# Exponential-map slices and logarithm steps placed at other steps of a fused attention and expert kernel

## The edit

Both sums of squares of the exponential map run in the slots of the squares (step 10 of the next batch's 64) where the second was at step 20 or later; the factors and what follows wait for step 24 of the batch where it was 20; the time and the adds for step 41 where it was 34. GpSimd starts `norms` at step 16 (was 14) and `time_parts` at step 34 (was 25). The time and the adds of a batch, which stood ahead of `projection(2 * b + 4)`, now stand behind it. For the logarithm of the later batches, the `Ln` of ScalarE moves from step 22 to 26, VectorE's last parts from 24 to 27, and the first scaling from 26 to 28.

```diff
@@ -452,9 +452,9 @@
                         pool.wait_ge(s["qkss_ready"], hb + 1)
                         pool_root(lambda ins: ins.then_inc(s["q0_ready"], 1), qss[hb % 2][:], qss[hb % 2][:], 1.0 + EPS)
                 for b in range(B - 1):
-                    if st == BSTEPS * (b + 1) + 14:
+                    if st == BSTEPS * (b + 1) + 16:
                         norms(b)
-                    if st == BSTEPS * (b + 1) + 25:
+                    if st == BSTEPS * (b + 1) + 34:
                         time_parts(b)
                 if st in Y_AT:
                     store(Y_AT.index(st))
@@ -513,7 +513,7 @@
                     act.wait_ge(s["gu_psum"], n + 1)
                     A(th[0:m, n % 2, :], bank(GU_BANK + n % 2)[0:m, 0:ST], ACT.Tanh, scale=0.5
                       ).then_inc(s["tanh_done"], 1)
-                if st == 22:
+                if st == 26:
                     act.wait_ge(s["log_ready"], 1)
                     A(number("ln", JT, NT), number("a", JT, NT), ACT.Ln).then_inc(s["ln_ready"], 1)
                 if st == 24:
@@ -847,28 +847,26 @@
                 for h in halves:
                     square(*h)
                     yield at
-                for sem_name, h in ((None, halves[0]), ("norm2_ready", halves[1])):
-                    if sem_name:
-                        sum_squares(lambda ins: ins.then_inc(s["norm2_ready"], 1), *h)
-                    else:
-                        sum_squares(L, *h)
-                    yield at + 10
+                sum_squares(L, *halves[0])
+                yield at
+                sum_squares(lambda ins: ins.then_inc(s["norm2_ready"], 1), *halves[1])
+                yield at + 14
                 dve.wait_ge(s["factors"], b + 1)
                 divide({n: number(n)[:, t0:t1] for n in col})
                 for h in halves:
-                    yield at + 10
+                    yield at + 14
                     scale(*h)
-                    yield at + 10
+                    yield at + 14
                     clip(*h)
                     square(*h)
-                    yield at + 10
+                    yield at + 14
                     sum_squares(L, *h)
                 dve.sem_inc(s["fss_ready"], 1)
-                yield at + 24
+                yield at + 31
                 dve.wait_ge(s["x0_ready"], b + 1)
                 set_time(t0, t1)
                 for h in halves:
-                    yield at + 24
+                    yield at + 31
                     add_attention(*h)
 
             adds = [0]
@@ -956,14 +954,14 @@
                 yield RANK_AT
                 for _ in place_tokens():
                     yield RANK_AT
-                yield 24
+                yield 27
                 dve.wait_ge(s["log_ready"], 1)
                 C = {n: number(n)[:, JT:NT] for n in col}
                 link(V.tensor_scalar(C["dne"], C["dn"], EPS, None, ALU.add))
                 link(V.reciprocal(C["rec"], C["dne"]))
                 dve.wait_ge(s["ln_ready"], 2)
                 log_map_last(C)
-                yield 26
+                yield 28
                 scale_v(2)
                 yield 31
                 expert_weights()
@@ -974,16 +972,16 @@
                 for b in range(B - 1):
                     first, at = exp_map(b), BSTEPS * (b + 1)
                     for slice_at in first:
-                        if slice_at == at + 34:
+                        if slice_at > at + QKV_AT[0]:
                             break
                         yield slice_at
                     if b < B - 2:
                         yield at + QKV_AT[0] + 1
                         scale_v(2 * b + 4)
+                        yield from projection(2 * b + 4)
                     yield slice_at
                     yield from first
                     if b < B - 2:
-                        yield from projection(2 * b + 4)
                         yield at + QKV_AT[1] + 1
                         scale_v(2 * b + 5)
                         yield from projection(2 * b + 5)
```

## The program it belongs to

```python
xn = _layernorm(x, axis=-1)
x = x + attn(xn, Wq, Wk, Wv, Wo) + ffn(xn, w_router, w_gate, w_up, w_down)

# attn
v = _log_map(mu, xn)                       # d * direc / (dn + EPS), d = arccosh(...)
q, k, vv = proj_h(v @ Wq.T), proj_h(v @ Wk.T), v @ Wv.T
at = softmax((-q0 * k0 + q[1:] . k[1:]) / dh ** 0.5)
out = at @ vv
return _project(_exp_map(mu, out @ Wo.T))

def _exp_map(x, v):
    vx = _inner(v, x)[..., None]
    v_tan = v + vx * x
    v_ns = jnp.maximum(_inner(v_tan, v_tan), 0.0)
    v_n = jnp.minimum(jnp.sqrt(v_ns + EPS)[..., None], 5.0)
    res = jnp.cosh(v_n) * x + jnp.sinh(v_n) * v_tan / (v_n + EPS)
    return _project(res)

def _project(x):
    sp = jnp.clip(x[..., 1:], -8.0, 8.0)
    x0 = jnp.sqrt(1.0 + jnp.sum(sp ** 2, axis=-1, keepdims=True) + EPS)
    return jnp.concatenate([x0, sp], axis=-1)
```

## Baseline

| | |
|---|---|
| time, median of 3 runs | 844.11 us (839.61 to 844.21) |
| profiled execution | 844.08 us, its span 842.3 us |
| TensorE matmul busy | 722.3 us (86%) |
| VectorE busy | 480.9 us (57%) |
| ScalarE busy | 543.0 us (64%) |
| GpSimd busy | 272.2 us (32%) |
| chain that ended last, by engine | PE 67%, DVE 16%, ACT 6%, POOL 6% |

### One profiled run, no edit

How to read it: one execution, slowest core, us unless ns; L and a number is a source line. 1 busy time by engine, 2 the same in 40 slices (tenths; PEclk the granted TensorE clock), 3 DMA queues, 4 the chain that set the end, 5 groups by cost and what they waited for, 6 DMA issues and landing times.

```text
span 842.3 us, 13410 instructions
## 1 busy us (share of the span) xinstructions
PE 722.3 (86%) x4932; PEld 334.0 (40%) x4932; DVE 480.9 (57%) x1281; ACT 543.0 (64%) x660; POOL 272.2 (32%) x544
## 2 busy tenths in 40 slices
PE   1799979999998599999999949998999994987981
PEld 0344322323444254544554524454454552432221
DVE  6653445443564567776556546766675654622847
ACT  2546788788776367657667717675677673685980
POOL 1160677772012534415112153352512106410000
PEclk9788989999999699999999959999999996997995
DMA  6300011113011112212212202211212210104100
GB/s 221 136 1 2 1 35 51 48 51 118 1 43 64 51 46 73 79 40 78 66 53 73 66 19 74 76 60 57 65 55 76 78 50 25 37 27 175 75 1 25
DMA packets 20017, 49.99 MB, mean 59 GB/s; under 512 B 4300, under 2 KB 9555, under 8 KB 19952
## 3 DMA queue, kind: packets, MB, share of 16 engines
q1 hardware_dynamic: 14976, 40.42, 14.6%
q0 software_dynamic: 4544, 8.44, 2.9%
q10 hardware_dynamic: 432, 0.27, 0.1%
HBM read 33.43 MB, written 16.59 MB: 59 GB/s over the span
## 4 chain that ended last, share of the span: by engine, by line
PE 67%; DVE 16%; ACT 6%; POOL 6%; issue 3%; DMA 1%; POOLq 0%; SPq 0%; DVEq 0%
PE ps L1160 22%; PE ps L1149 11%; PE ps L1178 11%; PE ps L1125 8%; ACT ex L504 5%; PE ps L1065 5%; PE ps L1114 4%; PE ps L1100 3%; POOL rtmp_pool L241 1%; PE ps L1138 1%; DVE qst L631 1%; DVE qkT L626 1%; DVE sq L816 1%; POOL c_a L241 1%; POOL rtmp_pool L242 1%
## 5 line engine op out<-in xcount | busy, mean ns | idle before, releaser
L504 ACT ACTIVATE ex<-ps 128x1024 f32<-128x1024 f32 x512 | 494.1, 1022 | 255.7 <-PE ps L1149 252.2
L1160 PE MATMUL ps<-ex,vaug 128*9 128x512 f32 x2048 | 279.1, 618 | 1.3 <-DVE osb L897 0.6
L1149 PE MATMUL ps<-qst,kst 32*128 32x512 f32 x1024 | 176.4, 512 | 13.9 <-ACT ex L504 10.8
L1149 PEld LDWEIGHTS ps<-qst,kst 32*128 32x128 f32 x1024 | 71.4, 188 | 219.7 <-ACT ex L504 184.4
L426 POOL DMA_INDIRECT expert_out<-ys_s,y_at x78 | 80.3, 1029 | 225.5 <-DVE ys_s L641 206.6
L1114 PE MATMUL ps<-qkT,pick 32*128 32x512 f32 x128 | 48.3, 458 | 41.6 <-DVE xs_lo L636 34.8
L1125 PE MATMUL ps<-w_ex,hT 128*128 128x128 f32 (+1 forms) x468 | 66.6, 295 | 14.5 <-DVE attn L650 6.8
L1178 PE MATMUL ps<-xs_hi,w_hi 128*128 128x256 f32 (+1 forms) x234 | 77.1, 329 | 1.7 <-DVE hT L915 1.7
L406 POOL DMA_INDIRECT expert_in<-xn_rows,slot x64 | 63.3, 989 | 21.3 <-issue 18.9
L1125 PEld LDWEIGHTS ps<-w_ex,hT 128*128 128x128 f32 (+1 forms) x468 | 58.8, 201 | 28.4 <-DVE attn L650 12.8
L1178 PE MATMUL ps<-xs_hi,w_lo 128*128 128x256 f32 (+1 forms) x234 | 65.8, 281 | 0.0
(11 more groups left out here) (208 smaller groups left out, 694.1 us busy)
## 6 DMA issues: line engine op xcount, KB each, us to landing
w_ex<-wpack SPq DMA_DIRECT2D x39, 544.0 KB, 3.6
xs_s<-expert_in SPq DMA_DIRECT2D x39, 129.0 KB, 3.8
expert_in<-w_ex SPq DMA_DIRECT2D x9, 512.0 KB, 7.0
x_all<-x SPq DMA_DIRECT2D x4, 512.0 KB, 3.9
xn_rows<-expert_out SPq DMA_DIRECT2D x4, 512.0 KB, 6.9
v_all<-expert_out SPq DMA_DIRECT2D x4, 512.0 KB, 7.6
out<-x_all SPq DMA_DIRECT2D x4, 512.0 KB, 2.6
expert_out<-ys_s,y_at POOLq DMA_INDIRECT x78, 3.2
```

The costliest lines, as they stand in the source:

```text
L504: A(ex[:, st % 2, 2 * hp:2 * hp + 2, :], ps[:, 2 * hp:2 * hp + 2, :], ACT.Exp, scale=DH ** -0.5, bias=SHIFT).then_inc(s["exp_done"], 1)
L1149: last = M(ps[:, h, :], kst[n % 2][rows, kb * P:(kb + 1) * P], qst[n % 2][rows, qh * QH:(qh + 1) * QH], start=True, stop=True)
L1160: last = M(bank(O_BANK)[32 * h:32 * h + VA, :], vaug[:, n // GB % 2, kb, at:at + VA], ex[:, st % 2, h, :], start=(kb == 0), stop=(kb == JT ...
```

## On the chip

The edit saved 5.6% of the run time.

The kernel after the change took 795.64 us (median of four runs, 794.62 to 797.14) beside 844.16 us for the kernel before (four runs as well): a ratio of 0.944, 95% interval 0.940 to 0.947, or 48.5 us less. The forecast was 803 us, so the gain came out larger than the 41 us expected.

A forecast was written before the change was run, and what follows sets the result against it. The prediction took TensorE to bound the kernel as long as VectorE feeds it, which the exponential map's wait for GpSimd breaks. It summed 844 - 45 + 4 = 803 us, range 793 to 816.

The forecast's parts named there:

- the 41 us expected: Whole kernel: 45 us gained over three batches less 4 us of allowances, from 844 to 803 us.
- The price of one stall: Exponential map, per batch: 11.5 us of idle TensorE plus about 3.5 us of clock and restart, in all 15 us.
- the clock's share: TensorE from 266 to 308 us: 1.3 us at 0.72 and 3.7 us at 0.85, about 3.5 of 5 us counted.
- the wait would vanish wholly: VectorE's wait for GpSimd's root and series, 36.1 us over three batches, should vanish in all three.
- The eight steps between GpSimd's start and the request: Steps 16 to 24 of the batch: about 23 to 26 us for a GpSimd chain of 14 us.
- 3 us for later queries and keys: GpSimd's time parts directly before its squares for the next queries: 3 us allowed as cost, VectorE's wait being 1.1 us.
- The 1 us for the scaling: Scaling pushed closer to its transposes: 1 us allowed as cost.
- The later logarithm steps: Logarithm of later batches: no term of its own; moved slices were said to fill idle VectorE time.
- three give 45 us: Exponential maps of three batches: 15 us gained in each, 45 us as the whole gain.
- The strongest way to be slower: Projection steps: VectorE waits of 4 us or more in several places, first stall moved to a 12 us wait; about 856 us.

## Review

### Why the prediction was right, and where its sum fell short

The main cause of the measured 48.5 us is the one that was forecast. VectorE asked for the factors of the exponential map right after it had handed over the second sum of squares, and GpSimd's chain of root and series takes 13.3 us in the trace before and 14.05 us after the change. VectorE stood still for 12 us in each of three batches, 36.1 us in all, with the reads of PSUM that TensorE needs behind it in its queue. With the second sum moved ahead alone, everything else as before, these waits vanished and the kernel went from 843.0 to 800.2 us. With that one sum put back in the changed kernel, 14.9 us of the wait came back and the time rose from 795.6 to 809.7 us.

The stall of the first batch in the kernel before, in the timeline of VectorE and then of GpSimd (start us, us, engine, line, operation; in brackets the idle time before it and what ended it):

```profile
265.13 0.67 DVE L819 TENSOR_REDUCE c_ss<-sq 128x4 f32<-128x508 f32 x1
...
266.73 0.42 DVE L915 SCALAR_TENSOR_TENSOR hT<-ga,ps 128x256 f32<-128x256 f32 x1
279.20 0.20 DVE L837 RECIPROCAL c_rec<-c_dne 128x8 f32<-128x8 f32 x1 [12.05 <-POOL c_dne L437]
...
280.36 0.42 DVE L912 SCALAR_TENSOR_TENSOR ga<-th,ps 128x256 f32<-128x256 f32 x1
```

```profile
265.89 0.26 POOL L434 TENSOR_SCALAR c_q<-c_ss 128x8 f32<-128x8 f32 x1 [20.93 <-DVE c_ss L819]
...
278.93 0.23 POOL L437 TENSOR_SCALAR c_dne<-c_z 128x8 f32<-128x8 f32 x1
```

By the Trainium skill, page "PSUM — Partial Sum Buffer", section "Engine vs sequencer instructions", the queues of ScalarE, VectorE and GpSimd are strict FIFO. The trace agrees: in the 12.05 us ahead of the reciprocal at 279.20 us VectorE ran nothing, though an expert gate stood behind it whose input ScalarE had finished at 268.15 us; it started at 280.36 us.

Point by point:

- The price of one stall was forecast as 15 us (11.5 us of idle TensorE and 3.5 us of clock and restart). Between VectorE's copies of steps 81 and 89 of the 256, the stretch that holds the stall, the kernel after took 14.97 us less: 11.88 us of idle time and 3.09 us of the same 170 matmuls at a granted clock of 1.00 where it was 0.78. It was the same in the other two batches (14.99 and 15.03 us).
- The idle share of that price was read from the trace, but the clock's share was in part luck. The prediction counted 1.3 us for matmuls that ran "at 0.72" from 266 to 282 us and 3.7 us for those at 0.85 from 282 to 308 us, and then took 3.5 us of these 5 without a working. In finer windows of the trace before (window and its length in us; busy us and instructions of PE, PEld, DVE, ACT and POOL; TensorE clock; DMA share, GB/s), all 34 matmuls of the first window ran at 1.00. The lower clock was granted while TensorE stood idle, and only the matmuls from 282 to 290 us, 7.07 us busy, paid for it:

```profile
266.00:270.00 4.00, 4.00 (x34) 2.13 (x34) 1.11 (x3) 3.91 (x5) 2.91 (x14) 1.00 0.03 12
270.00:274.00 4.00, 0.50 (x8) 0.00 (x0) 0.00 (x0) 0.45 (x2) 2.89 (x14) 0.87 0.00 0
274.00:282.00 8.00, 0.00 (x0) 0.00 (x0) 2.63 (x8) 0.00 (x0) 5.71 (x20) 0.50 0.02 7
282.00:290.00 8.00, 7.07 (x31) 3.89 (x31) 6.14 (x15) 1.94 (x2) 2.77 (x4) 0.50 0.12 38
290.00:298.00 8.00, 8.00 (x64) 3.99 (x60) 5.12 (x13) 6.63 (x9) 5.78 (x19) 1.00 0.25 91
```

- That the wait would vanish wholly was right. GpSimd was done at 271.07 us and VectorE asked at 277.76 us, 6.7 us to spare. The eight steps between GpSimd's start and the request were put at 23 to 26 us and took 20.7 us (257.02 to 277.76), so there was less to spare than forecast.
- The forecast allowed 3 us for later queries and keys, as GpSimd now makes its time parts right ahead of their squares. This was not used: VectorE's waits for those results were 1.1 us before and after.
- The 1 us for the scaling that now stands closer to its transposes was too small for what moved there. In the eight steps behind the factors TensorE waits 0.6 us for the scaled values and 0.6 us more for the attention reads. Those eight steps took 1.15 us longer in two batches and 0.5 us longer in the third, 2.8 us in all.
- The later logarithm steps were taken to cost nothing. In the trace the stretch around them (steps 17 to 33) is 1.5 us longer; with those steps put back in the changed kernel it was 41.6 us instead of 43.3, though for the whole kernel the difference of 1.9 us is within the intervals.
- The step that fell short is the sum of the gains: "three give 45 us" was taken as all there is. It left out a fourth stall. The first slice of the expert sums follows the last add of the third exponential map without a yield, so it ran near step 228 and waited 8.5 us for expert rows that were still being loaded. The change moved the adds seven steps later and took the slice with them behind the load. The line of this wait stood in the trace before, and the order of the queue in the code; neither entered the sum. With that slice alone held back to step 238 in the kernel before, the time fell from 843.0 to 835.7 us and the stretch of steps 225 to 233 from 25.8 to 18.2 us.

By the traces: 45.0 us for the three stalls and 7.9 us at the end, less 2.8 us of late VectorE work, 1.5 us around the logarithm and 1.5 us of clock that this one trace had in another place, make 47.1 us, beside the 46.9 us between the spans. That 803 us came within 8 us of the measured time is helped by luck: the 3 us allowed for GpSimd were not needed where they were put, and about as much was lost around the logarithm and to the clock, where nothing had been allowed.

The strongest way to be slower that the prediction named, new waits of VectorE in the projection steps and a stall that only moves, did not come: no wait of VectorE for GpSimd is longer than 0.6 us after the change. Most of the gain (42.8 of 48.5 us when tried alone) comes from moving one instruction, the second sum. With it in place, what was moved besides it brings 0.5 us a batch in one stretch and costs 1.15 us in the next. With the sum put back to step 20, the late factors cut the waits from 12.1 to 5.0 us each, but not to nothing. The later adds bring the 7.9 us at the end by way of the expert slice.

### What to carry to other kernels

In a schedule by program order, what a hand-over to another engine costs is its chain's duration less the time between giving the input and asking for the result: measure both and move the input earlier before moving the request later. When TensorE starves behind such a wait, add the clock to the price, which here was a quarter on top of the idle time (3.1 us on 11.9). In a queue made of a generator, code that follows the last yield of one job belongs to that job's step, whatever step the next yield names: look for waits in it.

### What the runs showed of the hardware

The clock's price was steady. Each stall of 12 us cost 3.1 us in its stretch of eight steps, with a mean granted clock of 0.78 between the two levels of 1.2 and 2.4 GHz, where 1.00 is the upper; the stretches behind were back at 1.00. In the first batch of the kernel before TensorE ran nothing from 270.5 to 282.1 us. The clock stood at 1.00 until 272 us and at 0.50, the lower level, from 274 to 290 us, the last 8 us of it with TensorE at work; from 290 us on it was 1.00 again.

With the second sum put back to step 20 in the changed kernel, VectorE's wait is 5.0 us and TensorE's gap 3.2 us (279.1 to 282.3 us). The lower level came behind this shorter gap too:

```profile
278.00:282.00 4.00, 1.09 (x8) 0.78 (x6) 1.58 (x4) 2.21 (x3) 2.95 (x10) 1.00 0.18 65
282.00:288.00 6.00, 5.68 (x28) 2.19 (x28) 4.49 (x12) 2.20 (x3) 3.35 (x5) 0.50 0.08 30
290.00:298.00 8.00, 7.88 (x60) 4.30 (x60) 6.71 (x17) 6.08 (x8) 2.26 (x3) 1.00 0.31 105
```

From the copy of step 81 to that of step 89 this kernel took 27.24 us at a mean clock of 1.00, 3.8 us more than the kernel after; the eight steps behind took 28.77 us at 0.88, 1.8 us more. In the other two batches the stretch behind had a clock of 0.94 and 0.93 and took 0.6 and 1.0 us more. By the Trainium skill, page "TensorE: Matmul & The Clock Gate", section "What's actually happening", the throttled state is the default and activity releases it. These rows agree: the clock fell while TensorE stood idle, and rose again while it worked.

The clock also made a difference that no part of the code explains: the stretch of steps 65 to 73 took 23.59 us at 0.93 in one trace and 22.04 to 22.06 us in five others. A difference of 1.5 us in one trace of this kernel, in a stretch that the change does not touch, can be the clock alone.
